# Buffers placed at multiples of 64 bytes, and 1500 keys cut as 512, 512 and 476

## The chip, the cores and the metric

The kernel runs on one Trainium2 chip, as one program on each of its 8 cores. Each core owns 2 of 16 batch rows and nothing is exchanged between cores, so all eight do the same work on their own data. The metric is device time in microseconds (us), and the slowest core sets it.

Of a core's engines the document speaks of TensorE (PE: matmuls out of the on-chip memory SBUF into the accumulators PSUM; PEld is its loading of weights), VectorE (DVE), ScalarE (ACT), GpSimd (POOL) and SyncE (SP), which issues every DMA of this kernel. The 16 DMA engines of a core move the data. SBUF has 128 partitions; an address below is a byte offset within a partition, the same for all of them.

## The reference

What is computed is a Flamingo-like block in two layers: gated cross-attention over a context and a gated mixture of experts, twice. The first cross-attention is the part that matters here:

```python
x = x + tanh(g_xattn[0]) * xattn(layernorm(x), ctx, ctx)      # 16 heads of 64
    # q: 16 x 56 tokens x 128, k = v = ctx: 16 x 1500 x 128
    scores = einsum('bhqd,bhkd->bhqk', q, k) / sqrt(64)
    out = einsum('bhqk,bhkd->bhqd', softmax(scores), v)
x = x + tanh(g_ffn[0]) * ffn(layernorm(x))                     # 8 experts, the best 224 tokens of each
x = x + tanh(g_xattn[1]) * xattn_masked(layernorm(x), ctx, ctx)  # 16 heads of 8
x = x + tanh(g_ffn[1]) * ffn2(layernorm(x))                    # 8 experts, the best 2 for each token
```

The router of the first expert layer ranks the tokens of all 16 batch rows, so every core computes the first attention for all 16, and only its own 2 rows from there on.

## The kernel before, in words

**The tiles.** The weights of the first attention are folded, so that scores are taken against the 128 columns of the context itself. For one batch row the 16 heads x 56 queries are 896 score rows, 7 tiles of 128 queries. With 16 batch rows there are 112 tiles (`TILES`), and nearly all of the time goes into one software-pipelined loop over them. Every float32 operand of these matmuls is split in a high bfloat16 (the upper half of the float32's bytes, or a rounded copy) and a low one (the remainder), and three products stand for one.

**One tile, tau:**
1. TensorE (`scores`) multiplies 128 queries by the 1500 keys in three pieces of 500 (`BANKK`), three matmuls each (`three`, L587 to L589), into three banks of PSUM. A bank holds 512 float32, so each piece leaves the last 12 of its bank unused. Two sets of three banks alternate.
2. VectorE (`maxima_of`, L1396, L1399) takes the maximum of the 1500 scores, as a view of three runs of 500.
3. ScalarE (`exponentials`, L1087) writes the exponentials as float32 into `prob_f[tau % 2]`, out of the same view, with a bias read from a tile; it then writes a bfloat16 copy of them (`probabilities_high`, L1097) into `prob_rows[tau % 2][0]`.
4. GpSimd (L551) writes what remains (float32 less high) into `prob_rows[tau % 2][1]`.
5. SP issues one DMA transpose for the high half and one for the low half (L377, L379), into one of three rings of `turned[tau % 3]`. A transpose turns 128 queries x 1536 keys (12 blocks of 128, the last padded with zeros) into 12 blocks of 128 keys x 128 queries.
6. TensorE (`outputs`, L717) multiplies the turned probabilities by the context rows, 36 matmuls in one bank. VectorE (L1390) scales the result.

**Where the row buffers are.** For even tiles both halves are views of `work` (12,288 and 15,360 B into it). For odd tiles the high half is `x_rows` and the low half a piece of `W2` (12,288 B into it). The rings are a piece of `W1` and two of `W2`; both names get their own contents only later. In the profile the names W1 and W2 both read `W`.

**What orders them.** ScalarE may overwrite a high half when its transpose of two tiles before has landed (`turned_hi`, the wait ahead of L1097); GpSimd the same for the low half (`turned_lo`, ahead of L551). SP runs its list in order: the high transpose of tau, the low one of tau, then, at fixed tiles, a piece of the next batch row's context (`load_cT`, `load_cx`, `CT_LOAD`, `CX_LOAD`), then the next tile. Scores for tile tau + 2 wait until the exponentials of tile tau are done.

**The context.** `context_T` (128 x 1500 float32 per batch row, two rows in turn) is loaded in three pieces of 500 keys, `context_rows` (12 blocks of 128 keys) in three pieces of 512 columns. GpSimd computes their low halves (`context_T_low` at L508, `context_rows_low` at L517), a piece at a time.

**The allocator.** `sb` takes tiles of SBUF one after the other, in the order in which the code names them. The first starts at byte 16,512, and each start is rounded up to a multiple of 32 B.

**The rest.** After the loop the second layer's masked attention scores 500 keys at a time with single matmuls (L915; its maxima at L1521 over two runs of 500 and L1524 over one), with exponentials at L1229. Ahead of the loop ScalarE evicts the folded queries with a bias (L1067).

Of the kernel before, what the change touches and what calls it, by code (L numbers as in the profile page):

```python
# [12 lines left out]
BF16 = mybir.dt.bfloat16  # L13
I32 = mybir.dt.int32
ALU = mybir.AluOpType
ACT = mybir.ActivationFunctionType
AX = mybir.AxisListType.X

CORES = 8
P = 128  # L20
NB, NQ, C = 16, 56, 128
NK = 1500
KC, KP = 12, 125
H = 16
TOK = NB * NQ
# [4 lines left out]
BANKK = 500  # L30
DH0, DH1 = 64, 8
E = 8
FF0, FF1 = 512, 256
# [12 lines left out]
XT = TOK // P  # L46
# [13 lines left out]
LOWS = 3  # L60
CT_LOAD, CX_LOAD = (-2, -1, 0), (2, 3, 4)
CT_LOW, CX_LOW = (-1, 0, 1), (3, 4, 5)
W_AT, W1_EARLY = 70, (0, 1, 2, 3, 7)
LOW_T, LOW_X = NK // LOWS, KC * C // LOWS


T1 = H // 2
# [4 lines left out]
VS = VW + 1  # L72
# [54 lines left out]
def flamingo(nc, x_T, x_rows, ctx_rows, ctx_T, w_fold, small_d, mask_d, earlier_d, W1_d, W2_d, w_l1, V1_d, V2_d, out):  # L127
    stack = ExitStack()
    with stack:
        def sb(name, shape, dt=F32):  # L130
            return stack.enter_context(nc.sbuf_tensor(name, shape, dt))
# [3 lines left out]
        def sem(name):  # L135
            if name not in sems:
                sems[name] = stack.enter_context(nc.semaphore(name))
            return sems[name]

        xT = sb("xT", [P, TOK])  # L140
        xn = sb("xn", [P, TOK])
        sq = sb("sq", [P, TOK])
        xn_s = sb("xn_split", [P, 2, TOK], BF16)
        xr = sb("x_rows", [P, XT, C])
        stats = sb("x_stats", [P, XT, 6])
        moments = sb("x_moments", [P, XT, 2])
        rstd = sb("x_rstd", [P, XT])
        qo = sb("queries_outputs", [P, 2, H * TOK], BF16)
        W1 = sb("W1", [P, E, FF0])
        W2 = sb("W2", [P, E, FF0 // P, C])  # L150
        MN = sb("M_N_split", [P, 2, 2, H * C], BF16)
        Ms, Ns = MN[:, 0], MN[:, 1]

        cT_mem = sb("context_T", [P, 2, NK])
        cx_mem = sb("context_rows", [P, 2 * KC * T1 * VS // 2])
        cT_low = sb("context_T_low", [P, 2, NK], BF16)
        cx_low = sb("context_rows_low", [P, 2, KC * C], BF16)
        work = sb("work", [P, 4608])
        small = sb("small", [P, SMALL])
        wl1 = sb("L1_proj_T", [P, 4, C])  # L160
        woT = wl1[:, 3, :]
# [28 lines left out]
        m_raw = sb("tile_score_maxima", [P, 4])  # L190
# [33 lines left out]
        prob_f = [work[:, NK * k:NK * (k + 1)] for k in range(2)]  # L224
# [32 lines left out]
        ps = stack.enter_context(nc.psum_tensor("ps", [P, 8 * 512], F32))  # L257
# [8 lines left out]
        def scores_of(tau):  # L266

            first = 3 * ((tau + 1) % 2) * 512
            return ps[:, first:first + 3 * 512].rearrange("p (j k) -> p j k", k=512)[:, :, 0:BANKK]

        def query_bank(k):
            return bank((6, 7, 0, 1)[k % 4] if k < H else LOOP_SIDE, HALF)
# [8 lines left out]
        def cT_part(par, a, columns):  # L281

            return cT_low[:, par, columns] if a else high(cT_mem[:, par, columns])
# [56 lines left out]
        def _(sp):  # L340
# [1 line left out]
            sp.dma_start(work[:, 0:2048], w_fold[:, 0:2048]).then_inc(sem("ld_qk"), 16)  # L342
            sp.dma_start(small[:, :], small_d).then_inc(sem("ld_small"), 16)
            def load_cT(b, k):
                part = slice(LOW_T * k, LOW_T * (k + 1))
                sp.dma_start(cT_mem[:, b % 2, part], ctx_T[b][:, part]).then_inc(sem(f"ld_cT{b % 2}{k}"), 16)

            def load_cx(b, k):
# [23 lines left out]
            for tau in range(TILES):  # L372
# [8 lines left out]
                if piece:  # L381

                    b, k = piece
# [4 lines left out]
                if piece:  # L388

                    b, k = piece  # L390
# [45 lines left out]
        def _(pool):  # L436
# [65 lines left out]
            def context_T_low(b, k):  # L502

                pool.wait_ge(sem(f"ld_cT{b % 2}{k}"), 16 * (b // 2 + 1))
                if b > 1:
                    pool.wait_ge(sem("sc_mm"), BT * (b - 1))
                part = slice(LOW_T * k, LOW_T * (k + 1))
                pool.tensor_tensor(cT_part(b % 2, 1, part), cT_mem[:, b % 2, part], cT_part(b % 2, 0, part), ALU.subtract  # L508
                                   ).then_inc(sem("cT_lo"), 1)

# [32 lines left out]
            for g in range(1 - LEAD, TILES):  # L543
                tau = g + LEAD - 1
# [16 lines left out]
            for m in range(12):  # L561
                par, g, k, keys = kv_item(m)
# [15 lines left out]
            for tau in range(STEPS1):  # L578
                for first, end, thirds in pool_lows(tau):
                    pool.wait_ge(sem("b_E"), 3 * tau + thirds)  # L580
                    part = slice(R1 * first, R1 * end)
# [3 lines left out]
        def three(pe, dst, w, m, start=True, stop=True):  # L585

            pe.matmul(dst, w(0), m(0), start=start, stop=False, skip_group_check=True)  # L587
            pe.matmul(dst, w(0), m(1), start=False, stop=False, skip_group_check=True)  # L588
            return pe.matmul(dst, w(1), m(0), start=False, stop=stop, skip_group_check=True)  # L589
# [8 lines left out]
        def _(pe):  # L598
# [22 lines left out]
            for t in range(XT):  # L621
                if t % 4 == 0:
                    pe.wait_ge(sem("x_normed"), min(t + 4, XT))
                last = pe.transpose(bank(t // 4)[:, P * (t % 4):P * (t % 4 + 1)], xr[:, t, :], ident[:, :])
# [51 lines left out]
            def scores(tau, pieces=range(3)):  # L676

                b, t = divmod(tau, BT)
                if 0 in pieces:
                    if tau < BT:  # L680
                        pe.wait_ge(sem("q_lo"), min(H, ceil_div(P * (t + 1), NQ)))
                    if tau == 0:
                        pe.wait_ge(sem("r_rows"), 2)
                    if tau == 1:
                        pe.wait_ge(sem("q_lo"), H)
                    if tau >= 2:
                        pe.wait_ge(sem("exp_f"), tau - 1)
                    if b == NB // 2 and t == 0:
                        pe.wait_ge(sem("q_lo"), 2 * H)
                dst = scores_of(tau)  # L690
                for j in pieces:
                    if t == 0:
                        pe.wait_ge(sem("cT_lo"), LOWS * b + j + 1)
                    last = three(pe, dst[:, j, :], lambda a: qo[:, a, P * tau:P * (tau + 1)],
                                 lambda a: cT_part(b % 2, a, slice(BANKK * j, BANKK * (j + 1))))
                if 2 in pieces:
                    last.then_inc(sem("sc_mm"), 1)

# [264 lines left out]
            for tau in range(STEPS1):  # L963
                j, b = tau % T1, tau // T1
# [3 lines left out]
                for g in range(3):  # L968
# [6 lines left out]
                    for c in range(4):  # L975
                        k = 4 * g + c
                        last = pe.matmul(bank(3 + g)[0:KP, R1 * c:R1 * (c + 1)], ks[0:KS_ROWS, b, j, KP * k:KP * (k + 1)],
                                         qs[0:KS_ROWS, qs_tile(tau)], start=True, stop=True)
# [63 lines left out]
        def _(act):  # L1042
# [39 lines left out]
            def exponentials(tau):  # L1082

                act.wait_ge(sem("minus_max"), tau + 1)
                if tau >= 2:
                    act.wait_ge(sem("p_lo"), tau - 1)
                act.activation(prob_f[tau % 2].rearrange("p (j k) -> p j k", k=BANKK), scores_of(tau), ACT.Exp,  # L1087
                               bias=m_neg[:, tau % 4:tau % 4 + 1], accum_out=sums[:, tau % 8:tau % 8 + 1]).then_inc(sem("exp_f"), 1)

            def probabilities_high(tau):  # L1090
# [127 lines left out]
            for tau in range(STEPS1):  # L1218
                j, b = tau % T1, tau // T1
# [4 lines left out]
                for g in range(3):  # L1224
                    act.wait_ge(sem("b_St"), 3 * tau + g + 1)
                    part = slice(4 * R1 * g, 4 * R1 * (g + 1))
# [22 lines left out]
        def _(dve):  # L1249
# [142 lines left out]
            def maxima_of(tau):  # L1392

                dve.wait_ge(sem("sc_mm"), tau + 1)
                now = slice(tau % 4, tau % 4 + 1)
                dve.tensor_reduce(m_raw[:, now], scores_of(tau), mybir.AxisListType.XY, ALU.max, negate=True).then_inc(sem("m_raw"), 1)  # L1396
                dve.wait_ge(sem("m_raw"), tau + 1)
                r = rcol[:, tau:tau + 1]
                dve.tensor_scalar(m_neg[:, now], m_raw[:, now], r, r, ALU.subtract, ALU.add).then_inc(sem("minus_max"), 1)  # L1399
# [156 lines left out]
            for tau in range(STEPS1):  # L1556
                j, b = tau % T1, tau // T1
# [127 lines left out]
```

## Time and profile before

| | before |
|---|---|
| median of 3 runs | 760.16 us (757.65 to 762.01) |
| the profiled execution | 758.07 us |
| its span, slowest core (of 744.4 to 756.4) | 756.4 us |
| PE busy | 657.6 us, 87% |
| POOL busy | 504.4 us, 67% |
| ACT busy | 458.9 us, 61% |
| DVE busy | 449.6 us, 59% |
| DMA packets, bytes | 370,808, 132.34 MB |
| of these under 512 B | 353,876 |

An engine's busy time is the time in which one of its instructions runs. The chain of waits starts at the last instruction and goes back, at each step to what released it, or to the instruction ahead of it on its engine; its shares add up to the span, and "SPq" is SP's issue of a DMA. A DMA share over 1 means that packets overlap on an engine. In a window, GB/s is what all 16 DMA engines moved.

### The profile page before, as it was taken

The page shows a single profiled execution, that of the slowest core. Times are in us where ns is not written, and L with a number is a line of the kernel's source. Part 1 is how long each engine was busy: PE and PEld are TensorE (multiplying, and loading weights), DVE is VectorE, ACT ScalarE, POOL GpSimd, SP SyncE. Part 2 cuts the span into 40 slices and gives each one's busy share as a digit, 9 for nine tenths or more (in the row PEclk, how much of TensorE's full clock was granted, in tenths as well). Part 3 has the DMA queues.
Part 4 walks back from the last instruction along what each step waited for, and adds up shares of the span by engine and source line. Part 5 has one row for each costly group of instructions (what it writes and reads, how often), then busy time and mean ns, then how long its engine had stood idle before and what let it go on. Part 6 is the DMA issues. An engine that isn't in the chain of part 4 may idle for free.

```text
span 756.4 us, 16434 instructions; the slowest of 8 cores (744.4 to 756.4 us)
## 1 busy us (share of the span) xinstructions
PE 657.6 (87%) x6643; PEld 477.2 (63%) x6643; DVE 449.6 (59%) x854; ACT 458.9 (61%) x608; POOL 504.4 (67%) x334
## 2 busy tenths in 40 slices
PE   5878999998989889999987988999997877199977
PEld 4445666776757657666664666766675667167877
DVE  4676665656645546644578555655378277179843
ACT  3677677666757566666575666676677276136541
POOL 7368778787778878787867788897867134038710
PEclk9999999999999999999999999999999899559988
DMA  8379999999999999999989999999989696930000
GB/s 251 102 138 197 178 224 193 202 171 232 200 205 208 205 198 219 225 205 222 213 175 204 213 225 219 216 234 211 224 132 204 182 147 144 117 153 2 3 1 4
DMA packets 370808, 132.34 MB, mean 175 GB/s; under 512 B 353876, under 2 KB 360132, under 8 KB 370220
## 3 DMA queue, kind: packets, MB, share of 16 engines
q1 hardware_dynamic: 370732, 131.29, 90.1%
q8 instruction: 53, 0.87, 0.5%
q14 instruction: 23, 0.19, 0.1%
HBM read 38.69 MB, written 1.65 MB: 53 GB/s over the span
## 4 chain that ended last, share of the span: by engine, by line
PE 37%; DMA 23%; SPq 11%; DVE 11%; ACT 7%; issue 5%; POOL 5%; ACTq 0%; DVEq 0%; POOLq 0%
PE ps L717 10%; DMA W<-work 9%; DMA W<-x_rows 6%; DVE tile_score_maxima L1396 5%; PE ps L587 5%; SPq L379 4%; PE ps L589 4%; PE ps L588 4%; ACT work L1087 4%; PE ps L937 3%; DMA W<-W 3%; DMA queries_outputs<-k_rows 3%; POOL work L551 3%; SPq L377 2%; SPq L415 2%
## 5 line engine op out<-in xcount | busy, mean ns | idle before, releaser
L717 PE MATMUL ps<-context_rows,W 128*128 128x128 bf16 (+1 forms) x2688 | 252.3, 221 | 20.8 <-DVE outputs_scaled L1390 19.3
L717 PEld LDWEIGHTS ps<-context_rows,W 128*128 128x128 bf16 (+1 forms) x2688 | 211.8, 97 | 36.5 <-DVE outputs_scaled L1390 25.9
L1396 DVE TENSOR_REDUCE tile_score_maxima<-ps 128x1 f32<-128x1500 f32 x112 | 191.5, 1710 | 59.1 <-PE ps L589 59.0
L551 POOL TENSOR_TENSOR work<-work 128x1500 bf16<-128x1500 f32 x56 | 170.1, 3037 | 76.0 <-ACT work L1097 68.7
L1087 ACT ACTIVATE work<-ps,minus_maxima 128x1500 f32<-128x1500 f32 x112 | 168.6, 1505 | 81.4 <-DVE minus_maxima L1399 79.2
L551 POOL TENSOR_TENSOR W<-work,x_rows 128x1500 bf16<-128x1500 f32 x56 | 170.1, 3037 | 57.0 <-ACT x_rows L1097 42.1
L717 PE MATMUL ps<-context_rows_low,W 128*128 128x128 bf16 x1344 | 167.0, 219 | 0.0
L587 PE MATMUL ps<-context_T,queries_outputs 128*128 128x500 bf16 x336 | 129.3, 385 | 21.1 <-ACT work L1087 20.0
L717 PEld LDWEIGHTS ps<-context_rows_low,W 128*128 128x128 bf16 x1344 | 131.3, 98 | 9.7 <-issue 0.4
L589 PE MATMUL ps<-context_T,queries_outputs 128*128 128x500 bf16 x336 | 128.9, 384 | 0.0
L588 PE MATMUL ps<-context_T_low,queries_outputs 128*128 128x500 bf16 x336 | 125.5, 374 | 0.0
L1097 ACT ACTIVATE work<-work 128x1500 bf16<-128x1500 f32 x56 | 81.4, 1453 | 50.2 <-DMA W<-work 49.8
L1097 ACT ACTIVATE x_rows<-work 128x1500 bf16<-128x1500 f32 x56 | 81.4, 1453 | 46.5 <-DMA W<-x_rows 46.2
L1390 DVE TENSOR_SCALAR outputs_scaled<-ps,reciprocal_sums 128x128 f32<-128x128 f32 x112 | 38.3, 342 | 67.4 <-PE ps L717 66.8
L587 PEld LDWEIGHTS ps<-context_T,queries_outputs 128*128 128x128 bf16 x336 | 32.6, 97 | 56.8 <-ACT work L1087 23.4
L582 POOL TENSOR_TENSOR work<-work 125x448 bf16<-125x448 f32 (+1 forms) x46 | 38.9, 872 | 40.4 <-ACT work L1229 40.4
L1266 DVE TENSOR_TENSOR queries_outputs<-ps,queries_outputs 128x512 bf16<-128x512 f32 (+1 forms) x32 | 19.9, 623 | 67.6 <-ACT queries_outputs L1102 67.6
L589 PEld LDWEIGHTS ps<-context_T,queries_outputs 128*128 128x128 bf16 x336 | 32.3, 96 | 42.3 <-issue 0.8
L588 PEld LDWEIGHTS ps<-context_T_low,queries_outputs 128*128 128x128 bf16 x336 | 32.6, 97 | 29.2 <-issue 1.6
L508 POOL TENSOR_TENSOR context_T_low<-context_T 128x500 bf16<-128x500 f32 x48 | 50.0, 1044 | 0.1
L517 POOL TENSOR_TENSOR context_rows_low<-context_rows 128x512 bf16<-128x512 f32 x48 | 49.8, 1040 | 0.2 <-POOL stacked_query_weights L532 0.2
L1347 DVE SCALAR_TENSOR_TENSOR queries_outputs<-ps,qbias,queries_outputs 128x448 bf16<-128x448 f32 x32 | 20.7, 679 | 30.3 <-ACT queries_outputs L1067 30.2
(277 smaller groups left out, 818.1 us busy)
## 6 DMA issues: line engine op xcount, KB each, us to landing
context_rows<-in_ctx_rows SPq DMA_DIRECT2D x48, 256.0 KB, 3.8
context_T<-in_ctx_T SPq DMA_DIRECT2D x48, 250.0 KB, 3.7
W<-in_W SPq DMA_DIRECT2D x3, 768.0 KB, 5.9
queries_outputs<-mask_bias_and_ones SPq DMA_DIRECT2D x6, 375.0 KB
queries_outputs<-k_rows SPq DMA_DIRECT2D x6, 375.0 KB
M_N_split<-in_V SPq DMA_DIRECT2D x1, 2048.0 KB, 24.5
W<-work SPq DMA_TRANSPOSE x112, 4.3
W<-in_W SPq DMA_DIRECT2D x5, 256.0 KB, 4.3
```

Source lines behind the costliest of these rows:

```text
L508: pool.tensor_tensor(cT_part(b % 2, 1, part), cT_mem[:, b % 2, part], cT_part(b % 2, 0, part), ALU.subtract).then_inc(sem("cT_lo"), 1)
L517: pool.tensor_tensor(cx_part(b % 2, 1, part), cx_float(b % 2)[:, part], cx_part(b % 2, 0, part), ALU.subtract).then_inc(sem("cx_lo"), 1)
L551: pool.tensor_tensor(lo, prob_f[tau % 2], hi, ALU.subtract).then_inc(sem("p_lo"), 1)
L582: pool.tensor_tensor(p_l[:, tau % 2, part], p_f[:, tau % 2, part], high(p_f[:, tau % 2, part]), ALU.subtract).then_inc(sem("b_lo"), 1)
L587: pe.matmul(dst, w(0), m(0), start=start, stop=False, skip_group_check=True)
L588: pe.matmul(dst, w(0), m(1), start=False, stop=False, skip_group_check=True)
L589: return pe.matmul(dst, w(1), m(0), start=False, stop=stop, skip_group_check=True)
L717: last = pe.matmul(bank(OT, C), v[0:n, a, c, :], cx_part(b % 2, low, slice(C * c, C * (c + 1)))[0:n], start=a + c + low == 0, stop=a == 1 ...
L1087: act.activation(prob_f[tau % 2].rearrange("p (j k) -> p j k", k=BANKK), scores_of(tau), ACT.Exp, bias=m_neg[:, tau % 4:tau % 4 + 1], accu ...
L1097: act.activation(prob_rows[tau % 2][0][:, 0:NK], prob_f[tau % 2], ACT.Copy).then_inc(sem("p_hi"), 1)
L1390: dve.tensor_scalar(o_n[:, t, :], bank(OT, C), rden[:, tau % 8:tau % 8 + 1], None, ALU.mult).then_inc(sem("pv_out"), 1)
L1396: dve.tensor_reduce(m_raw[:, now], scores_of(tau), mybir.AxisListType.XY, ALU.max, negate=True).then_inc(sem("m_raw"), 1)
```

## The change

The tiles that are loaded by DMA or take part in the transposes are allocated first, largest views in front: `work`, `x_rows`, `W1`, `W2`, `queries_outputs`, `context_rows`, `context_T`. A row of `context_T` gets a pitch of 1504 elements in place of 1500. The keys are loaded, split and scored in pieces of 512, 512 and 476, which fill whole banks, so that a tile's 1500 scores lie without gaps and are read as one run. No instruction is added, removed or moved.

```diff
-LOW_T, LOW_X = NK // LOWS, KC * C // LOWS
+LOW_X = KC * C // LOWS
+KEY_PIECES = (slice(0, 512), slice(512, 1024), slice(1024, NK))
+KEYS_PITCH = NK + 4
...
+        work = sb("work", [P, 4608])
+        xr = sb("x_rows", [P, XT, C])
+        W1 = sb("W1", [P, E, FF0])
+        W2 = sb("W2", [P, E, FF0 // P, C])
+        qo = sb("queries_outputs", [P, 2, H * TOK], BF16)
+        cx_mem = sb("context_rows", [P, 2 * KC * T1 * VS // 2])
+        cT_mem = sb("context_T", [P, 2, KEYS_PITCH])
         xT = sb("xT", [P, TOK])
         xn = sb("xn", [P, TOK])
         sq = sb("sq", [P, TOK])
         xn_s = sb("xn_split", [P, 2, TOK], BF16)
-        xr = sb("x_rows", [P, XT, C])
         stats = sb("x_stats", [P, XT, 6])
         moments = sb("x_moments", [P, XT, 2])
         rstd = sb("x_rstd", [P, XT])
-        qo = sb("queries_outputs", [P, 2, H * TOK], BF16)
-        W1 = sb("W1", [P, E, FF0])
-        W2 = sb("W2", [P, E, FF0 // P, C])
         MN = sb("M_N_split", [P, 2, 2, H * C], BF16)
...
-        cT_mem = sb("context_T", [P, 2, NK])
-        cx_mem = sb("context_rows", [P, 2 * KC * T1 * VS // 2])
         cT_low = sb("context_T_low", [P, 2, NK], BF16)
         cx_low = sb("context_rows_low", [P, 2, KC * C], BF16)
-        work = sb("work", [P, 4608])
...
-            return ps[:, first:first + 3 * 512].rearrange("p (j k) -> p j k", k=512)[:, :, 0:BANKK]
+            return ps[:, first:first + NK]
...
-                part = slice(LOW_T * k, LOW_T * (k + 1))
+                part = KEY_PIECES[k]
...
-                    last = three(pe, dst[:, j, :], lambda a: qo[:, a, P * tau:P * (tau + 1)],
-                                 lambda a: cT_part(b % 2, a, slice(BANKK * j, BANKK * (j + 1))))
+                    last = three(pe, dst[:, KEY_PIECES[j]], lambda a: qo[:, a, P * tau:P * (tau + 1)],
+                                 lambda a: cT_part(b % 2, a, KEY_PIECES[j]))
...
-                act.activation(prob_f[tau % 2].rearrange("p (j k) -> p j k", k=BANKK), scores_of(tau), ACT.Exp,
+                act.activation(prob_f[tau % 2], scores_of(tau), ACT.Exp,
...
-                dve.tensor_reduce(m_raw[:, now], scores_of(tau), mybir.AxisListType.XY, ALU.max, negate=True).then_inc(sem("m_raw"), 1)
+                dve.tensor_reduce(m_raw[:, now], scores_of(tau), AX, ALU.max, negate=True).then_inc(sem("m_raw"), 1)
```

The change of `part` stands twice, in `load_cT` and in `context_T_low`.

## Rows read from the trace of the kernel before

**Rows 1.** The page, part 1: busy us, share, instructions of each engine.
```profile
PE 657.6 (87%) x6643; PEld 477.2 (63%) x6643; DVE 449.6 (59%) x854; ACT 458.9 (61%) x608; POOL 504.4 (67%) x334
```

**Rows 2.** Windows, the loop: us, engines' busy time (instructions), clock, DMA, GB/s.
```profile
60.00:600.00 540.00, 493.10 (x5209) 350.12 (x5206) 316.29 (x530) 349.23 (x377) 413.29 (x196) 0.99 1.08 204
```

**Rows 3.** The chain of waits, 60 to 600 us: shares by line.
```profile
by line: PE ps L717 13.9%; DMA W<-work 12.2%; DMA W<-x_rows 8.7%; DVE tile_score_maxima L1396 6.4%; SPq L379 5.8%; issue 5.7%; PE ps L587 5.5%; PE ps L589 5.2%; PE ps L588 5.0%; ACT work L1087 4.7%; SPq L377 3.1%; POOL work L551 3.0%; DMA W
```

**Rows 4.** Waits: engine, line, releaser: us in total, times, longest us.
```profile
ACT work L1097 <- DMA W<-work: 49.8, 30, 4.6
...
ACT x_rows L1097 <- DMA W<-x_rows: 46.2, 33, 3.5
...
POOL W L551 <- DMA W<-W: 12.9, 13, 2.8
...
POOL work L551 <- DMA W<-work: 7.3, 5, 3.5
```

**Rows 5.** DMA issues: count, KB each, median us to landing.
```profile
context_rows<-in_ctx_rows SPq DMA_DIRECT2D x48, 256.0 KB, 3.8
...
context_T<-in_ctx_T SPq DMA_DIRECT2D x48, 250.0 KB, 3.7
```

**Rows 6.** Windows in even tiles' transposes: first, last of 56 high, 56 low.
```profile
43.91:44.74 0.83, 0.83 (x5) 0.38 (x4) 0.79 (x2) 0.83 (x1) 0.83 (x1) 1.00 1.28 291
...
583.40:584.25 0.85, 0.00 (x0) 0.00 (x0) 0.85 (x4) 0.85 (x1) 0.00 (x0) 1.00 1.28 289
...
46.91:47.75 0.84, 0.73 (x4) 0.39 (x5) 0.80 (x2) 0.84 (x1) 0.84 (x1) 1.00 1.27 289
...
585.04:585.88 0.84, 0.84 (x11) 0.84 (x9) 0.84 (x2) 0.00 (x0) 0.84 (x1) 0.50 1.27 288
```

**Rows 7.** Windows in odd tiles' transposes: first, last of 56 high, 56 low.
```profile
48.60:49.80 1.20, 1.20 (x18) 0.96 (x17) 0.62 (x1) 1.20 (x2) 1.04 (x1) 1.00 1.13 201
...
589.74:590.98 1.24, 0.25 (x5) 0.28 (x6) 0.69 (x1) 0.17 (x1) 0.00 (x0) 1.00 1.12 198
...
50.56:51.76 1.20, 1.20 (x16) 0.86 (x13) 1.16 (x3) 1.05 (x1) 1.20 (x2) 1.00 1.12 202
...
591.64:592.80 1.16, 1.16 (x15) 1.16 (x13) 0.00 (x0) 0.00 (x0) 0.00 (x0) 0.52 1.14 208
```

**Rows 8.** Groups by shape: count, busy us, mean ns of one, idle before.
```profile
L1396 DVE TENSOR_REDUCE tile_score_maxima<-ps 128x1 f32<-128x1500 f32 x112 | 191.5, 1710 | 59.1 <-PE ps L589 59.0
...
L1087 ACT ACTIVATE work<-ps,minus_maxima 128x1500 f32<-128x1500 f32 x112 | 168.6, 1505 | 81.4 <-DVE minus_maxima L1399 79.2 <-POOL W L551 1.0 <-POOL work L551 0.8
...
L587 PE MATMUL ps<-context_T,queries_outputs 128*128 128x500 bf16 x336 | 129.3, 385 | 21.1 <-ACT work L1087 20.0 <-DVE queries_outputs L1347 1.0
...
L588 PE MATMUL ps<-context_T_low,queries_outputs 128*128 128x500 bf16 x336 | 125.5, 374 | 0.0
...
L1097 ACT ACTIVATE x_rows<-work 128x1500 bf16<-128x1500 f32 x56 | 81.4, 1453 | 46.5 <-DMA W<-x_rows 46.2
...
L508 POOL TENSOR_TENSOR context_T_low<-context_T 128x500 bf16<-128x500 f32 x48 | 50.0, 1044 | 0.1
...
L517 POOL TENSOR_TENSOR context_rows_low<-context_rows 128x512 bf16<-128x512 f32 x48 | 49.8, 1040 | 0.2 <-POOL stacked_query_weights L532 0.2
...
L1229 ACT ACTIVATE work<-ps 125x448 f32<-125x448 f32 x48 | 22.7, 542 | 10.5 <-PE ps L977 10.5
...
L1067 ACT ACTIVATE queries_outputs<-ps,qbias 128x448 bf16<-128x448 f32 x32 | 19.3, 628 | 8.0 <-PE ps L589 4.5 <-DVE qbias L1319 3.5
...
L1521 DVE TENSOR_REDUCE mx<-ps 112x1 f32<-112x1000 f32 x16 | 19.1, 1195 | 14.7 <-PE ps L915 14.5
...
L1524 DVE TENSOR_REDUCE mx<-ps 112x1 f32<-112x500 f32 x16 | 10.7, 668 | 0.0
```

More of the change, by code:

```diff
@@ L506, in context_T_low @@
                     pool.wait_ge(sem("sc_mm"), BT * (b - 1))
-                part = slice(LOW_T * k, LOW_T * (k + 1))
+                part = KEY_PIECES[k]
                 pool.tensor_tensor(cT_part(b % 2, 1, part), cT_mem[:, b % 2, part], cT_part(b % 2, 0, part), ALU.subtract
```

## The prediction

> **What bounds the kernel now.** I read the busy time first, then the long loop alone, then the chain of waits, then the transfers. TensorE is busy for 87% of the span [rows 1]. Between 60 and 600 us, where the first layer's 112 tiles run, it is busy for 493.1 of 540 us, and at the same time the DMA engines show a share of 1.08, so both are nearly full [rows 2]. The chain of waits of that stretch says which of the two ends last: besides TensorE's lines it gives 12.2% and 8.7% to transposes landing out of `work` and `x_rows`, and 5.8% and 3.1% to SP issuing them (L379, L377), together 29.8% or 161 of the 540 us [rows 3]. The list of waits has the same places from the other side: ScalarE's copy at L1097 stands 49.8 us waiting until a transpose has left `work` and 46.2 us until one has left `x_rows`, GpSimd's L551 12.9 and 7.3 us for the low halves [rows 4]. So the transposes matter, in about a third of the loop, and TensorE has only 47 us of idle time there to give back.
>
> **Where the sources lie.** The diff changes no semaphore, no order of instructions and no count of them. It changes addresses, and it cuts 1500 keys as 512, 512 and 476 in place of three times 500. So the addresses have to be worked out. The allocator of this program starts at byte 16,512 of a partition and rounds each start up to 32 B; the sizes are in the code. Before, `work` starts at 178,432, a multiple of 256; its probability rows (12,288 and 15,360 B into it) are multiples of 256 too. `x_rows` starts at 30,848: a multiple of 64, but 128 over a multiple of 256. The fourth row buffer, 12,288 B into `W2`, is 160 over one, and 32 over a multiple of 64. All three rings that the transposes write lie 160 over a multiple of 256 and 32 over one of 64. After, `work` starts at 16,512, `x_rows` at 34,944, `W1` at 38,528 and `W2` at 54,912: every source and every ring is a multiple of 64, and every one of them is 128 over a multiple of 256.
>
> Does the trace show that this matters? Even tiles are transposed out of `work`, odd ones out of `x_rows` (high) and `W2` (low). I laid a window into the middle of each of the 224 transposes (its packets 500 to 1450 of 1536) and read the rate. Of the 112 windows of even tiles, 92 run at 255 GB/s or more, with 289 and 291 as typical rows, and 3 between 185 and 235 [rows 6]. Of the 112 windows of odd tiles, only 43 run at 255 or more and 45 lie between 185 and 235 (18 of 56 out of `x_rows`, 27 of 56 out of `W2`), such as 201, 202 and 208 [rows 7]. Nearly all the others (15 even, 18 odd) are below 185, stretched by something that hits both alike. So a second, slower pace exists, the sources in `work` hardly know it, and a source that is a multiple of 64 but 128 over a multiple of 256 falls into it in a third of its transposes. That is the place to which the change brings all four sources.
>
> The Trainium skill, "DMA: Bandwidth & Descriptors", section "How a descriptor splits into AXI transactions", says that a read must start at a 256 B boundary, so that a piece which starts off one costs additional beats of 32 B; counted its way, 256 B that start 128 over take 12 in place of 8 (an estimate). The odd windows near 205 GB/s agree in direction; the 43 odd ones at 255 or more do not. By the rule as it stands the sum would be the 18 us of rival (D), by the rows it is the 7 us below.
>
> **Price of that.** One transpose moves 128 x 1536 x 2 B = 393 KB: 1.36 us at 289 GB/s, 1.91 us at 206, a middle of the lower pace; 0.55 us more [rows 6, 7]. I let the even tiles behave as the odd ones do: of their 56 high transposes 18 in place of 2 run near 206 GB/s, of the 56 low ones 27 in place of 1, 42 more, 42 x 0.55 = 23 us of transfer time. On the path lies the share in which the chain runs through transposes and their issue, 29.8%: 23 x 0.298 = **+7 us**. The ends: none of it, if TensorE's 493 of 540 us cover it, and all of the 23 us, if the DMA engines, fuller then, become the bound of the whole loop. I take the share, since the chain was read in the stretch where it applies. SP issues in order, so a low transpose that takes longer holds the next tile's high one and the context loads behind it; that is in the share of L379 and L377.
>
> **The other parts, each near nothing.**
> *The rings (destinations).* They go from 32 over a multiple of 64 to a multiple of 64. No row has a transpose into an aligned ring. The bounds: no effect, or, if this is what holds the odd tiles back, their 45 windows below 235 GB/s rise to 290 (a rival). The even tiles run at 289 into the same unaligned rings [rows 6], so I take nothing.
> *The loaded buffers.* Before, pieces of `context_T` start at all residues of 64 (a piece is 2000 B long) and 250 KB land in 3.7 us; pieces of `context_rows` start at multiples of 64 and 256 KB land in 3.8 us [rows 5]. That is 14.8 ns per KB for both: no alignment is worth anything here. The first two pieces grow to 256 KB and land 0.1 us later, the last shrinks. SP issues them four tiles ahead of the GpSimd step that waits for them, which covers the 0.1 us; without that cover it is 16 x 0.1 = 1.6 us.
> *The score pieces on TensorE.* Nine matmuls per tile and 1500 columns per pass stay (L587 and L588) [rows 8]. Nothing.
> *The reads of the scores* become one run in place of three. On VectorE two runs of 500 take 1195 ns and one takes 668 (L1521, L1524) [rows 8]: 527 ns for 500 more elements; three runs then ought to take 668 + 2 x 527 = 1722, and L1396 takes 1710. A start of a run costs nothing that can be saved. On ScalarE L1087 takes 1505 ns for 1500 elements with a bias out of a tile. That bias costs 86 ns where one run of 448 is read (628 at L1067 against 542 at L1229), and without it 1419 are left, less than the 1453 of L1097, which reads one run. So nothing is there to gain either; if it were 30 ns a tile, 112 x 0.03 x 0.047 (L1087's share of the chain [rows 3]) is 0.2 us.
> *GpSimd's low halves.* 512 columns take 1040 ns at L517, 500 take 1044 at L508 [rows 8]: three pieces take the same together, to 0.1 us per batch.
> *Tiles that lose a multiple of 64* (`context_T_low`, `context_rows_low`): read by TensorE alone; the same reads out of the unaligned `context_T` are in the rows at 385 ns against 374 (L587, L588) [rows 8], at most 336 x 0.011 = 3.7 us if the address were the reason. The ends of matmuls are modelled, and I take zero.
>
> **The rivals.** *(B) The address is not it* and the pace of odd tiles has another cause (what else moves at that time): then nothing is left of the sum, and the time stays at 760. For it: 43 of 112 odd windows keep 255 or more from the same addresses [rows 7]. Against it: only 3 of 112 even ones leave it.
> *(C) Faster: a multiple of 64 is what counts, at the ring.* Then the 45 odd transposes near 206 GB/s become 3, as among the even ones: 42 x 0.55 x 0.298 = -7 us, 753. It decides if windows after show odd tiles near 290. For it: the low odd rows, the only source off 64, are at the lower pace most often (27 of 56). Against it: `x_rows` is a multiple of 64 and falls to it 18 times, and even tiles keep 289 into rings that are not. The gain cannot pass the 47 us of TensorE's idle time.
> *(D) Every even transpose drops to 206*, not two fifths: 109 x 0.55 x 0.298 = +18 us, 778. It is what the boundary at 256 does if it is hit each time. That is the rule of the Trainium skill's "DMA: Bandwidth & Descriptors", "How a descriptor splits into AXI transactions", taken whole.
>
> **How the numbers follow.** The profiled execution took 758.07 us for a span of 756.4, so 1.7 us lie around it, and it stands 2.1 us below the median of the three runs, 760.16. Its sum is 758.07 + 7 = 765.1; against the median the forecast is 767. Chances: forecast (A) 0.48, (B) 0.22, (C) 0.22, (D) 0.08. About 0.5% (3.8 us) is what a measurement of this kernel can tell from no change. Of (A) a quarter falls within that, as its lower end is zero, so slower has 0.36 + 0.08 = 0.44, same 0.12 + 0.22 and a part of (C), 0.36, faster 0.20. The range reaches from (C)'s 753, less 1 us of scatter, to (D)'s 778; below and above it I leave about one in ten each. (A) alone, from 760 to 783, is likeliest between 762 and 775.
>
> **What would show it.** (A): windows in even tiles at 185 to 235 GB/s in some 40 of 112, odd ones as before, ScalarE's wait for `work` longer than 49.8 us. (B): even windows stay near 290 and odd ones mixed. (C): odd windows near 290, the waits for `x_rows` and `W2` shorter. (D): all even windows near 206. L1396, L1087 and L508's sum must stay within 1%; a shorter L1087 or L1396 would show my reading of runs wrong. A ring that lands faster than 289 GB/s would show that I was wrong to take nothing for the destinations.

## The result and the profile after

| | before | after |
|---|---|---|
| median of 4 runs each | 759.66 us (757.65 to 762.01) | 769.87 us (766.27 to 774.92) |
| ratio, 95% interval | | 1.0173 (1.0107 to 1.0239) |
| the profiled execution | 758.07 us | 768.61 us |
| its span, slowest core | 756.4 us | 766.9 us (of 754.6 to 766.9) |

The changed kernel is slower by 1.1% to 2.4%, 10.2 us between the medians and 10.5 between the two spans. Here and below ratios leave out executions in a slower state of the chip (among them the profiled ones of experiments 2 and 5); medians do not. Each experiment's ratio is to executions of the kernel before that were run beside it.

Its line numbers are two higher than before's from the attention's helpers on (L1099 is before's L1097, L719 its L717). The first part of the page after, against [rows 1]:

```profile
PE 654.6 (85%) x6565; PEld 479.2 (62%) x6643; DVE 452.0 (59%) x854; ACT 459.0 (60%) x608; POOL 504.1 (66%) x334
```

No engine is busy for much longer than before: VectorE by 2.4 us and the weight loads by 2.0, both at about 60% of the span. (PE's count is 78 short of its weight loads' 6643: those matmul records are missing, so its busy time can't be compared.) The time is in waiting, so the chain of waits from 60 to 600 us comes next, shares by line, against [rows 3]:

```profile
by line: DMA W<-work 15.7%; DMA W<-x_rows 15.3%; PE ps L719 13.9%; DVE tile_score_maxima L1398 7.0%; PE ps L590 6.4%; PE ps L591 5.8%; PE ps L589 5.1%; ACT work L1089 5.0%; issue 4.8%; SPq L381 2.4%; ACT work L1099 2.1%; DVE queries_outputs
```

Transposes out of `work` and `x_rows` were 12.2% and 8.7% of the loop's chain; they are 15.7% and 15.3%. SP's issue of them fell in return, from 5.8% (low halves, L379) and 3.1% (high, L377) to 2.4% (L381) and, further down the same chain, 0.8% (L379). The waits say the same from the other side (engine, line, releaser: us in total, times, longest), against [rows 4]:

```profile
ACT x_rows L1099 <- DMA W<-x_rows: 58.1, 31, 3.4
...
ACT work L1099 <- DMA W<-work: 45.0, 32, 3.3
...
POOL W L553 <- DMA W<-W: 16.3, 10, 3.0
POOL work L553 <- DMA W<-work: 15.5, 15, 2.4
```

The four waits for transposes add up to 134.9 us, against 49.8 + 46.2 + 12.9 + 7.3 = 116.2 before: 18.7 us more. But these two views are of different cores, the slowest of each execution. As means of the eight cores, ScalarE's wait for `work` went from 43.4 to 49.2 us and for `x_rows` from 41.0 to 53.9, GpSimd's for `W` from 11.2 to 16.2 and for `work` from 8.7 to 17.6: all four grew, by 32.6 us together, and most for `x_rows`. Next, windows over packets 500 to 1450 of single transposes of even tiles, first and last of the 56 high ones, then of the 56 low ones (us, busy time of PE, PEld, DVE, ACT and POOL, clock, DMA share, GB/s), against [rows 6]:

```profile
44.13:45.29 1.16, 1.16 (x7) 0.49 (x6) 0.93 (x3) 1.02 (x1) 1.16 (x2) 1.00 1.14 210
...
594.12:595.35 1.23, 0.48 (x7) 0.48 (x8) 1.23 (x4) 0.44 (x1) 0.71 (x1) 0.93 1.13 197
...
47.14:48.36 1.22, 1.00 (x5) 0.57 (x7) 0.89 (x3) 1.22 (x1) 1.14 (x1) 1.00 1.11 197
...
595.98:597.13 1.15, 1.15 (x14) 1.15 (x12) 1.15 (x1) 0.00 (x0) 1.15 (x1) 0.50 1.14 211
```

The same four transposes ran at 291, 289, 289 and 288 GB/s. In full, windows between 185 and 235 GB/s, called the lower pace from here on, are 13 of the 56 high and 28 of the 56 low even ones, where 2 and 1 were; of the odd ones 18 and 27, exactly as before.

The loads and the other groups hold still. DMA issues (count, KB each, us to landing), against [rows 5]:

```profile
context_rows<-in_ctx_rows SPq DMA_DIRECT2D x48, 256.0 KB, 3.7
context_T<-in_ctx_T SPq DMA_DIRECT2D x32, 256.0 KB, 3.6
context_T<-in_ctx_T SPq DMA_DIRECT2D x16, 238.0 KB, 3.6
```

Groups by shape (line, engine, operation, out<-in, count, busy us, mean ns), against [rows 8]:

```profile
L1398 DVE TENSOR_REDUCE tile_score_maxima<-ps 128x1 f32<-128x1500 f32 x112 | 191.6, 1710 | 61.4 <-PE ps L591 61.2
...
L1089 ACT ACTIVATE work<-ps,minus_maxima 128x1500 f32<-128x1500 f32 x112 | 168.5, 1505 | 83.1 <-DVE minus_maxima L1401 80.0 <-POOL W L553 1.9 <-POOL work L553 0.7
...
L510 POOL TENSOR_TENSOR context_T_low<-context_T 128x512 bf16<-128x512 f32 x32 | 34.3, 1072 | 0.1
...
L510 POOL TENSOR_TENSOR context_T_low<-context_T 128x476 bf16<-128x476 f32 x16 | 15.7, 980 | 0.0
```

One run of 1500 takes VectorE 1710 ns and ScalarE 1505, as three runs of 500 did. GpSimd's two sizes of piece make 34.3 + 15.7 = 50.0 us, as before.

### The profile page after: what moved, and what is told of

Read it like the earlier page. It is cut to its first block, busy times and chain, and to the rows that moved or that the text cites. A ratio compares the mean times of both kernels' runs of the same rounds, so it can differ in the third digit from the quotient of the medians.

```text
span 766.9 us, 16356 instructions; the slowest of 8 cores (754.6 to 766.9 us)
## 1 busy us (share of the span) xinstructions
PE 654.6 (85%) x6565; PEld 479.2 (62%) x6643; DVE 452.0 (59%) x854; ACT 459.0 (60%) x608; POOL 504.1 (66%) x334
## 4 chain that ended last, share of the span: by engine, by line
PE 39%; DMA 28%; DVE 12%; ACT 8%; SPq 5%; issue 4%; POOL 2%; ACTq 0%; DVEq 0%; POOLq 0%
DMA W<-work 11%; PE ps L719 11%; DMA W<-x_rows 11%; DVE tile_score_maxima L1398 5%; PE ps L590 5%; PE ps L591 5%; PE ps L589 4%; ACT work L1089 4%; PE ps L939 3%; DMA queries_outputs<-k_rows 3%; DMA k_rows<-context_rows_low 2%; SPq L417 2%; ACT work L1099 2%; PE ps L979 2%; PE ps L917 2%
## 5 line engine op out<-in xcount | busy, mean ns | idle before, releaser
L719 PE MATMUL ps<-context_rows,W 128*128 128x128 bf16 (+1 forms) x2688 | 254.1, 222 | 19.6 <-DVE outputs_scaled L1392 18.2
L719 PEld LDWEIGHTS ps<-context_rows,W 128*128 128x128 bf16 (+1 forms) x2688 | 213.1, 97 | 34.9 <-DVE outputs_scaled L1392 24.6
L1398 DVE TENSOR_REDUCE tile_score_maxima<-ps 128x1 f32<-128x1500 f32 x112 | 191.6, 1710 | 61.4 <-PE ps L591 61.2
L1089 ACT ACTIVATE work<-ps,minus_maxima 128x1500 f32<-128x1500 f32 x112 | 168.5, 1505 | 83.1 <-DVE minus_maxima L1401 80.0
L719 PE MATMUL ps<-context_rows_low,W 128*128 128x128 bf16 x1344 | 167.4, 219 | 0.0
L719 PEld LDWEIGHTS ps<-context_rows_low,W 128*128 128x128 bf16 x1344 | 131.2, 98 | 9.2 <-issue 0.8
L590 PE MATMUL ps<-context_T_low,queries_outputs 128*128 128x512 bf16 x335 | 126.2, 377 | 12.4 <-ACT work L1089 8.1
L591 PE MATMUL ps<-context_T,queries_outputs 128*128 128x512 bf16 (+1 forms) x323 | 124.8, 386 | 0.1
L589 PE MATMUL ps<-context_T,queries_outputs 128*128 128x512 bf16 (+1 forms) x272 | 105.0, 386 | 21.0 <-ACT work L1089 17.7
L1099 ACT ACTIVATE x_rows<-work 128x1500 bf16<-128x1500 f32 x56 | 81.4, 1453 | 58.6 <-DMA W<-x_rows 58.1
L1099 ACT ACTIVATE work<-work 128x1500 bf16<-128x1500 f32 x56 | 81.4, 1453 | 45.4 <-DMA W<-work 45.0
L510 POOL TENSOR_TENSOR context_T_low<-context_T 128x512 bf16<-128x512 f32 (+1 forms) x48 | 49.9, 1041 | 0.1
L519 POOL TENSOR_TENSOR context_rows_low<-context_rows 128x512 bf16<-128x512 f32 x48 | 49.8, 1039 | 0.2 <-POOL stacked_query_weights L534 0.2
L1349 DVE SCALAR_TENSOR_TENSOR queries_outputs<-ps,qbias,queries_outputs 128x448 bf16<-128x448 f32 x32 | 20.7, 679 | 29.8 <-ACT queries_outputs L1069 29.8
```

The lines of the kernel that those rows point to most:

```text
L519: pool.tensor_tensor(cx_part(b % 2, 1, part), cx_float(b % 2)[:, part], cx_part(b % 2, 0, part), ALU.subtract).then_inc(sem("cx_lo"), 1)
L719: last = pe.matmul(bank(OT, C), v[0:n, a, c, :], cx_part(b % 2, low, slice(C * c, C * (c + 1)))[0:n], start=a + c + low == 0, stop=a == 1 ...
L1089: act.activation(prob_f[tau % 2], scores_of(tau), ACT.Exp, bias=m_neg[:, tau % 4:tau % 4 + 1], accum_out=sums[:, tau % 8:tau % 8 + 1]).the ...
L1099: act.activation(prob_rows[tau % 2][0][:, 0:NK], prob_f[tau % 2], ACT.Copy).then_inc(sem("p_hi"), 1)
L1398: dve.tensor_reduce(m_raw[:, now], scores_of(tau), AX, ALU.max, negate=True).then_inc(sem("m_raw"), 1)
```

## The experiments

The theory going in was that the starts of the transposes' sources against a multiple of 256 B make the loss (even tiles) and that the pieces and the rings make nothing. The rivals: the pieces or the shifted tiles of the rest cost something; the rings' addresses matter; what counts is a multiple of 64.

**1. Everything of the change, 128 B further on.** One unused tile in front moves all sources and rings to multiples of 256.

```diff
+        pad = sb("pad", [P, 32])
         work = sb("work", [P, 4608])
```

> The changed kernel with a pad of 128 B ahead of the first tile, so that all four row buffers and all three rings of the transposes start at multiples of 256 B instead of 128 over one. Theory S (a source that starts off a multiple of 256 B falls to the lower pace): windows inside even and odd tiles both near 290 GB/s, hardly any of the 224 between 185 and 235; the 45 odd ones of the kernel before come back too, 42 x 0.55 us x 0.298 = 7 us, so about 752 us, 18 us below the changed kernel. Theory R (the loss has to do with the rings or with what lies where, not with the sources' start): windows mixed as in the changed kernel, about 770 us.

753.27 us (747.35 to 755.4), a ratio to before of 0.9896 (0.9858 to 0.9935). Windows in odd tiles, last high and last low, against [rows 7]; then the waits:

```profile
584.36:585.21 0.85, 0.00 (x0) 0.00 (x0) 0.69 (x1) 0.13 (x1) 0.00 (x0) 1.00 1.26 286
...
585.90:586.76 0.86, 0.86 (x11) 0.86 (x9) 0.00 (x0) 0.00 (x0) 0.00 (x0) 0.50 1.25 281
```

```profile
ACT x_rows L1100 <- DMA W<-x_rows: 41.1, 27, 3.4
...
ACT work L1100 <- DMA W<-work: 38.7, 27, 3.0
...
POOL W L554 <- DMA W<-W: 11.1, 6, 3.2
...
POOL work L554 <- DMA W<-work: 6.7, 6, 2.5
```

Seven windows of 224 are left at the lower pace, and the four waits fall to 97.6 us (as means of the eight cores to 86.4, from 104.2 before). With 128 B the same change turns from a loss into a gain of 1.0% over the kernel before; the order of the tiles and the pieces carry no loss of their own. This is the version that beats both kernels.

**2. The odd sources alone, in the kernel before.** The rings stay 160 B over a multiple of 256.

```diff
-                      (xr[:, :, :].rearrange("p t c -> p (t c)")[:, 0:HALF_ROW].bitcast(BF16),
-                       W2_flat[:, 4 * HALF_ROW:5 * HALF_ROW].bitcast(BF16)))
+                      (xr[:, :, :].rearrange("p t c -> p (t c)")[:, 32:32 + HALF_ROW].bitcast(BF16),
+                       W2_flat[:, 3096:3096 + HALF_ROW].bitcast(BF16)))
```

> The kernel before, with the two views that hold the odd tiles' probabilities moved by 128 B (x_rows) and 96 B (W2), so that they start at multiples of 256 B; no tile and no ring moves. Theory S: odd windows go from 45 of 112 between 185 and 235 GB/s to a few, and the time to about 752 us (760 less 7). Theory R (the rings, still 32 over a multiple of 64, hold the odd tiles back, or the place of x_rows and W2 does): odd windows stay mixed, 760 us.

The ratio is 0.9896 (0.9853 to 0.9938), the same as in 1 to within the 0.4% that each leaves open. Last odd windows, high and low:

```profile
591.29:592.15 0.86, 0.00 (x0) 0.00 (x0) 0.40 (x1) 0.43 (x1) 0.00 (x0) 0.50 1.24 282
...
592.83:593.68 0.85, 0.85 (x11) 0.85 (x10) 0.00 (x0) 0.00 (x0) 0.00 (x0) 0.50 1.25 286
```

The rings lie on multiples of 256 in 1 and off any multiple of 64 here, with the same gain. So the destinations' addresses are worth nothing that these runs can tell, and rival (C)'s cause falls.

**3. The even sources alone, in the kernel before,** moved to 128 over a multiple of 256.

```diff
-        prob_rows = ((work[:, 4608 - 2 * HALF_ROW:4608 - HALF_ROW].bitcast(BF16), work[:, 4608 - HALF_ROW:4608].bitcast(BF16)),
+        prob_rows = ((work[:, 3040:3040 + HALF_ROW].bitcast(BF16), work[:, 3808:3808 + HALF_ROW].bitcast(BF16)),
```

> The kernel before, with only the two views in work moved down by 128 B, so that the even tiles' probabilities start 128 over a multiple of 256, as in the changed kernel; no tile, no ring and no odd view moves. Theory S: even windows between 185 and 235 GB/s go from 3 of 112 to about 41, as in the changed kernel, and the time to its 770 us: the whole loss from this one displacement. Theory R: 760 us.

774.96 us (769.12 at the lowest), ratio 1.0178 (1.0117 to 1.024): the whole loss of the change, with nothing else of it. Chain of waits from 60 to 600 us, by line:

```profile
by line: DMA W<-x_rows 18.7%; DMA W<-work 16.9%; PE ps L717 12.5%; DVE tile_score_maxima L1396 6.1%; PE ps L587 5.2%; PE ps L589 4.9%; PE ps L588 4.8%; ACT work L1087 4.5%; issue 4.0%; SPq L379 2.8%; ACT work L1097 2.0%; DMA W<-W 2.0%; ACT 
```

Here too the transposes out of `x_rows`, whose address was not touched, grow most in the chain.

**4. The pieces alone, in the kernel before,** at the old addresses: the edits of the change from `KEY_PIECES` down, without the allocations and the pitch of 1504.

```diff
-            return ps[:, first:first + 3 * 512].rearrange("p (j k) -> p j k", k=512)[:, :, 0:BANKK]
+            return ps[:, first:first + NK]
...
-                part = slice(LOW_T * k, LOW_T * (k + 1))
+                part = KEY_PIECES[k]
```

> The kernel before with only the second half of the change: pieces of 512, 512 and 476 keys and scores read as one run, at the old addresses. The prediction puts this at nothing: 760 us within 2 us, L1396's reduction at 1710 ns and L1087's exponentials at 1505. A rival, that these pieces carry part of the 10 us that the change lost: 763 us or more.

762.34 us, ratio 0.9992 (0.9951 to 1.0032). The reads of the scores by shape:

```profile
L1397 DVE TENSOR_REDUCE tile_score_maxima<-ps 128x1 f32<-128x1500 f32 x112 | 191.5, 1710 | 63.4 <-PE ps L590 63.2
...
L1088 ACT ACTIVATE work<-ps,minus_maxima 128x1500 f32<-128x1500 f32 x112 | 168.8, 1507 | 79.6 <-DVE minus_maxima L1400 76.5 <-POOL W L552 2.0 <-POOL work L552 0.7
```

The pieces are worth nothing, within 0.5%.

**5. Four different starts, in the kernel before:** 32, 64, 192 and 224 over a multiple of 256, to see whether the penalty grows with the offset, and whether 64 and 192, multiples of 64, come off better.

```diff
-        prob_rows = ((work[:, 4608 - 2 * HALF_ROW:4608 - HALF_ROW].bitcast(BF16), work[:, 4608 - HALF_ROW:4608].bitcast(BF16)),
-                      (xr[:, :, :].rearrange("p t c -> p (t c)")[:, 0:HALF_ROW].bitcast(BF16),
-                       W2_flat[:, 4 * HALF_ROW:5 * HALF_ROW].bitcast(BF16)))
+        prob_rows = ((work[:, 3016:3016 + HALF_ROW].bitcast(BF16), work[:, 3792:3792 + HALF_ROW].bitcast(BF16)),
+                      (xr[:, :, :].rearrange("p t c -> p (t c)")[:, 16:16 + HALF_ROW].bitcast(BF16),
+                       W2_flat[:, 3088:3088 + HALF_ROW].bitcast(BF16)))
```

> The kernel before with its four row buffers at four other starts over a multiple of 256 B: even high 32, even low 64, odd high 192, odd low 224; no tile and no ring moves. Two readings of what a start off the boundary costs. Graded (each 32 B of the row that lie beyond the next boundary add a 32 B beat, as the Trainium skill counts in DMA: Bandwidth & Descriptors, How a descriptor splits into AXI transactions): against 290 GB/s for 12 steps, the lower pace would be 290 x 12/13 = 268 at 32, 290 x 12/14 = 249 at 64, 193 at 192 and 183 at 224. Flat (a start off the boundary costs the same, however far off): 198 to 215 GB/s in all four, as measured at 128 and 160. A third, that a multiple of 64 is enough: the windows at 64 and 192 near 290, those at 32 and 224 lower. Time: 770 to 775 us if all four classes are at the lower pace as often as the changed kernel's, 760 if even tiles hardly lose.

Ratio 1.0138 (1.0056 to 1.022). First window of each start: 32 (even, high), 64 (even, low), 192 (odd, high), 224 (odd, low):

```profile
44.22:45.38 1.16, 1.16 (x7) 0.48 (x5) 0.92 (x3) 1.01 (x1) 1.16 (x2) 1.00 1.13 210
...
47.21:48.44 1.23, 1.23 (x6) 0.58 (x7) 0.91 (x3) 1.23 (x1) 1.15 (x1) 1.00 1.10 198
...
49.20:50.43 1.23, 1.23 (x24) 1.23 (x23) 1.06 (x1) 0.85 (x2) 1.05 (x1) 1.00 1.11 197
...
51.14:52.33 1.19, 1.19 (x11) 0.66 (x9) 1.19 (x2) 1.07 (x1) 1.19 (x1) 1.00 1.14 204
```

The lower pace has one level, whatever the offset, and neither 64 nor 192 escapes it. How often it comes differs by the place in the order, not by the offset: 16 and 13 of 56 for the high halves, 25 and 25 for the low ones. The counts of all these kernels, windows at the lower pace of 56 in each place, each from one profiled execution:

| kernel | ratio | sources, B over a multiple of 256 | even high | even low | odd high | odd low |
|---|---|---|---|---|---|---|
| before | 1 | 0, 0, 128, 160 | 2 | 1 | 18 | 27 |
| after | 1.0173 | 128, 128, 128, 128 | 13 | 28 | 18 | 27 |
| 1 | 0.9896 | 0, 0, 0, 0 | 1 | 2 | 2 | 2 |
| 2 | 0.9896 | 0, 0, 0, 0 | 1 | 1 | 3 | 1 |
| 3 | 1.0178 | 128, 128, 128, 160 | 15 | 25 | 15 | 26 |
| 4 | 0.9992 | 0, 0, 128, 160 | 0 | 1 | 14 | 20 |
| 5 | 1.0138 | 32, 64, 192, 224 | 16 | 25 | 13 | 25 |

**6. The transposes by themselves.** If the start alone makes the pace, why does half of the odd ones escape? A kernel with nothing but transposes of the same shape: for each start eight back to back, then three singly.

```diff
+OFFSETS = (0, 32, 64, 128, 160, 224)
...
+            for offset in OFFSETS:
+                for k in range(BURST):
+                    transpose(offset, k)
+                all_landed()
+                for k in range(SINGLES):
+                    transpose(offset, k)
+                    all_landed()
```

> Leaves out the whole computation: SP issues transposes of the same size out of one buffer, for starts of 0, 32, 64, 128, 160 and 224 B over a multiple of 256, each time eight one behind the other and then three, each of which lands before the next is issued; the rings start at multiples of 256, no other engine works and nothing is loaded. If the start alone makes the lower pace, the eight run near 290 GB/s at 0 and near 206 at all the others. If it takes the company of other work (loads, engines that read and write beside it), all of them run near 290.

Windows over packets 500 to 1450 of the first single transpose at each of the six starts, in their order (us, POOL busy, clock, DMA share, GB/s):

```profile
18.86:19.70 0.84, 0.00 (x0) 1.00 1.27 288
46.37:47.53 1.16, 0.00 (x0) 1.00 1.12 210
74.99:76.15 1.16, 0.00 (x0) 1.00 1.12 209
103.90:105.08 1.18, 0.00 (x0) 1.00 1.12 208
132.48:133.64 1.16, 0.00 (x0) 1.00 1.14 209
161.12:162.29 1.17, 0.00 (x0) 1.00 1.14 208
```

With nothing else moving, every start tried off the boundary has the lower pace, in all 55 transposes of the five starts, and none of the 11 on it has (237 GB/s at the least). So the start is sufficient, and what needs a cause is the escape. From first to last packet, a single transpose takes 1.61 us on the boundary and 2.03 to 2.09 us off it.

**7. A load ahead.** In the whole kernel SP issues pieces of the context ahead of some transposes. So: pairs of transposes behind a 256 KB load still under way, behind nothing, and behind the same load once it has landed, at starts 0 and 128.

```diff
+                        if kind != "none":
+                            load()
+                        if kind == "load landed":
+                            load_landed()
+                        for r in range(RINGS):
+                            transpose(offset, r)
+                        all_landed()
+                        if kind == "load ahead":
+                            load_landed()
```

> Leaves out the whole computation: SP issues pairs of transposes out of one buffer, at a start on a multiple of 256 B and then at one 128 over, each time four pairs directly behind a load of 256 KB that has not landed, four pairs with nothing ahead, and four pairs behind a load that has landed. It asks why, in the whole kernel, many transposes from off the boundary keep the higher pace: high transposes that SP issues within 0.3 us behind a context load mostly keep it there, those that come later mostly do not. Theory Q (a load still under way ahead of a transpose keeps it at the higher pace): at 128 over, the first of each pair near 290 GB/s behind the load that has not landed, and near 206 in the two other cases; on the boundary 290 in all three. Theory N (the load has nothing to do with it, only the engines that work beside it in the kernel do): near 206 in all three cases at 128 over.

Start 128, windows over packets 500 to 1450. First and second transpose behind a load under way, for the second and third pair; then the first one behind nothing, twice; then behind a landed load, twice:

```profile
87.29:88.14 0.85, 0.00 (x0) 1.00 1.27 284
88.76:89.60 0.84, 0.00 (x0) 1.00 1.27 289
93.15:94.00 0.85, 0.00 (x0) 1.00 1.27 287
94.60:95.65 1.05, 0.00 (x0) 1.00 1.16 232
...
104.18:105.41 1.23, 0.00 (x0) 1.00 1.10 196
...
109.86:111.07 1.21, 0.00 (x0) 1.00 1.12 200
...
129.54:130.79 1.25, 0.00 (x0) 1.00 1.09 195
138.00:139.24 1.24, 0.00 (x0) 1.00 1.11 196
```

Behind a load under way the first of a pair keeps 266 to 287 GB/s in all four pairs, and the second falls back in three of four (214, 289, 232, 214). Behind nothing, or behind a load that has landed, all 16 show the lower pace (195 to 212). On the boundary 23 of the 24 run at 255 or more in the three cases, and one, a second of a pair, at 209. So behind a load still in flight a transpose mostly escapes the penalty, and behind one that has landed it does not.

The whole kernel agrees. In the packet records of all eight cores before, high odd transposes that SP issued within 0.3 us after a load are at the lower pace in 15 of 271 cases, those issued later behind one in 51 of 65; after, high even ones in 17 of 305 and 37 of 47. From a source on the boundary it is 17 of 298 (high even ones of before, promptly behind a load), so that many are there without any penalty. High odd ones promptly behind a transpose are at the lower pace in 69 of 86 cases, and of the 26 that come later behind one, 9 are and 16 run below it.

The low halves, always behind a transpose, fall to it in half of the cases. What separates them in the same records is how long they stand in the queue. Of the low odd ones of before, those whose first packet moved less than 1.9 us after SP began to issue them are at the lower pace in 230 of 306 cases, those with 2.0 us or more in 6 of 110; of all low halves after, in 424 of 588 and 8 of 266. At waits of 1.7 to 1.9 us a load ahead still makes a difference (6 of 132 high odd ones at the lower pace, 109 of 143 low odd ones behind a transpose). No run changes the wait alone, so whether it is the load or what it does to the queue that keeps the penalty away stays open.

## Why the prediction was right, and where it was off

**The cause and its place** were right and are shown: 3 gives the whole loss by the even sources alone (1.0178 against 1.0173), and 1 removes it with all else in place. Rival (B) is out by 3, rival (C) by the kernel after itself (its rings are multiples of 64, and 18 and 27 odd windows stay at the lower pace), by 2 (rings off a multiple of 64 cost nothing) and by 5 (a source at a multiple of 64 gains nothing).

**The count** was good: the forecast gave the even tiles the odd ones' behaviour, 45 at the lower pace and 42 more than before; 41 came, 38 more, with the odd ones unchanged. The guess behind it, that an even transpose meets the same mixture as an odd one, is borne out by the two columns of low halves (28 and 27). Rival (D), every one of them, failed because part of the transposes run behind a load (7) or after a long wait in the queue.

By the rows, 41 of 112 even windows are at the lower pace. The Trainium skill, "DMA: Bandwidth & Descriptors", section "How a descriptor splits into AXI transactions", says that a read off the 256 B boundary fetches from the boundary below and pays for the bytes that it does not use. The traces agree that the boundary is at 256 (6: 288 GB/s on it, 208 to 210 off it), but by its way of counting a start 32 over would cost one more beat of 32 B and one 224 over seven (an estimate), where 5 and 6 show one level from 32 to 224; the measurement decides.

**The size was too small, and two terms were off against each other.** The term was 42 x 0.55 x 0.298 = +7 us. The medians say +10.2, and the ratio 8 to 18 us.

The transfer time was taken too high. From first to last packet the 224 transposes of a core took 430.3 us before and 442.9 after (means of the eight cores in the profiled executions): 12.6 us more, not 23. One transpose off the boundary takes 0.42 to 0.48 us longer (6), not 0.55, and the changes in the rest of the 224 are in the 12.6 as well.

The share on the path was taken far too low, and this is the step that failed: 10.2 of 12.6 us is 0.8, not 0.298. Run 1 says the same in the other direction. Its transposes took 418.6 us, 11.7 less than before's, and it gained 1.04% or 7.9 us (4.9 to 10.8), a share of 0.7. That the forecast's formula gives 6.7 us for the 41 windows which 1 took from the lower pace is therefore luck, as it is in part that +7 came so near to +10.2. Of the two ends that the forecast named, none of the added time and all of it, the second was the nearer.

The chain read after does not give that share either: the four lines that made the 29.8% are 34.2% (15.7 + 15.3 + 2.4 + 0.8). What such a share does not price is that one transpose holds up the next. The forecast saw this order of issue, but took it to be in the share of L379 and L377, which shrank. From the end of the instruction that writes an odd high half to the last packet of its transpose, 6.56 us passed before and 6.96 after (means of the eight cores), although the transfer itself stayed the same (2.03 and 2.05): SP issued it 0.29 us later. The other three kinds came 0.36 to 0.48 us later too. That this is where the rest of the share comes from is argued from these times; no run takes the order of issue apart.

**Where the wait appears** was right in direction and wrong in weight. ScalarE's wait for `work` was to grow past 49.8 us; on the core of the page after it is 45.0, and as a mean of the eight cores it grew from 43.4 to 49.2. The wait for `x_rows`, whose own transposes did not change, grew by twice as much (12.9 us against 5.8), and GpSimd's for the low half in `work` by 8.9. 28 of the 41 are low halves, and SP's list has the low half of an even tile just ahead of the high half of the odd one, which fits the later issue above; 3 has the waits for `x_rows` and for the low half grown as well (to 54.5 and 19.7 as means). No run separates the high from the low halves.

**The parts taken at nothing** are nothing: the pieces (4: 0.9992), the rings (2 equals 1 within the intervals), L1398 and L1089 unchanged to the ns, the low halves 50.0 us, the loads 3.6 to 3.7 us. The upper bound of 3.7 us for the low tiles that lose a multiple of 64 doesn't show either: the matmuls on `context_T_low` stay the faster ones after (382 ns against 394 for 512 columns of `context_T`, 366 against 375 for 476), as they were before.

## What to carry to other kernels

Work out the start of every source of an SBUF-to-SBUF DMA transpose and put it on a multiple of 256 B; a multiple of 64 is worth nothing, and one unused tile of 128 B was here the difference between 1.7% lost and 1.0% won. An order of allocations is a change to every address behind it, so compare the addresses of the transfers' sources, not the names, when a kernel with the same instructions gets another time. The share that a kind of transfer has in a chain was no price for making it longer or shorter: 0.7 to 0.8 of the transfer time taken off or added came out in the time, where the chain gave 0.3, and transfers issued in order came later behind the longer ones.

## What was not expected of the hardware

The penalty has one level: about 208 GB/s singly and 196 back to back, from 32 to 224 B off the boundary, against 288. The destination's address does not matter (0.9896 with rings 32 over a multiple of 64 and with rings on multiples of 256). And behind a 256 KB load still in flight a transpose escapes the penalty (284 and 287 GB/s at 128 over), while behind one that has landed it does not (195 and 196). Low halves that stood in the queue for 2.0 us or more mostly escape it too (6 of 110 at the lower pace, against 230 of 306 below 1.9 us).
